# A graph layer's edge part on one core: high and low halves of the means stacked on 128 partitions before they are transposed

**Profiler page.** How to read it: one execution, slowest core, us unless ns; L and a number is a source line. 1 busy time by engine, 2 the same in 40 slices (tenths; PEclk the granted TensorE clock), 3 DMA queues, 4 the chain that set the end, 5 groups by cost and what they waited for, 6 DMA issues and landing times.

```text
span 880.4 us, 32606 instructions
## 1 busy us (share of the span) xinstructions
PE 792.2 (90%) x11466; PEld 734.3 (83%) x11467; DVE 710.4 (81%) x2328; ACT 491.9 (56%) x998; POOL 443.7 (50%) x429
## 2 busy tenths in 40 slices
PE   5588999999999999999999679898988887999996
PEld 4377889999888888889999579898988887999995
DVE  8599979989888878888986088888889887577785
ACT  1144656566655566556656435555555553678775
POOL 3065667777777777777776220000001000678883
PEclk9779999999999999999999979999999999899999
DMA  8345687676667766678764388899997781011111
GB/s 194 94 135 150 182 159 233 206 237 204 206 206 224 215 211 205 204 222 228 202 194 159 101 272 263 276 271 291 275 283 229 222 246 32 13 60 48 59 59 60
DMA packets 170992, 161.40 MB, mean 183 GB/s; under 512 B 111654, under 2 KB 151705, under 8 KB 170830
## 3 DMA queue, kind: packets, MB, share of 16 engines
q1 hardware_dynamic: 152398, 102.18, 42.3%
q0 software_dynamic: 18560, 58.82, 19.5%
HBM read 95.32 MB, written 65.63 MB: 183 GB/s over the span
## 4 chain that ended last, share of the span: by engine, by line
PE 62%; POOL 11%; DVE 8%; DMA 8%; issue 6%; ACT 3%; SPq 0%; ACTq 0%; DVEq 0%; POOLq 0%
PE ps L840 22%; PE ps L785 16%; POOL sorted_rows L530 8%; PE ps L892 8%; DMA sorted_rows<-payload,idx 6%; PE ps L717 6%; PE ps L876 5%; POOL sorted_rows L536 3%; DVE onehot L1135 2%; DVE perm L1045 1%; ACT payload L586 1%; PE ps L734 1%; DVE picked L1033 1%; DVE pre L1030 1%; PE ps L772 1%
## 5 line engine op out<-in xcount | busy, mean ns | idle before, releaser
L530 POOL DMA_INDIRECT sorted_rows<-payload,idx x264 | 300.6, 1139 | 140.2 <-issue 60.7
L785 PE MATMUL ps<-attr_buf,perm 128*128 128x198 bf16 x3168 | 311.7, 256 | 19.6 <-DVE perm L1045 13.4
L785 PEld LDWEIGHTS ps<-attr_buf,perm 128*128 128x128 bf16 x3168 | 289.6, 97 | 38.2 <-issue 19.8
L586 ACT CAST payload<-ps 128x792 bf16<-128x792 f32 x264 | 213.7, 830 | 190.2 <-PE ps L785 160.1
L1045 DVE TENSOR_SCALAR perm<-place_of,pos 128x470 bf16<-128x470 int16 x792 | 240.0, 363 | 19.3 <-PE ps L785 17.6
L1135 DVE TENSOR_SCALAR onehot<-node_of,sup 128x256 bf16<-128x256 int16 x903 | 197.2, 290 | 60.1 <-PE ps L840 28.2
L840 PE MATMUL ps<-sup,onehot 128*128 128x65 bf16 x6192 | 204.2, 195 | 32.9 <-DVE onehot L1135 25.7
L840 PEld LDWEIGHTS ps<-sup,onehot 128*128 128x128 bf16 x6192 | 201.6, 98 | 35.7 <-issue 35.7
L642 ACT ACTIVATE apart<-node_of,sup 128x256 bf16<-128x256 int16 x129 | 65.5, 508 | 112.0 <-PE ps L840 106.7
L565 POOL TENSOR_TENSOR h_low<-pre,h_high 128x500 fp32r<-128x500 f32 x50 | 62.2, 1263 | 114.3 <-ACT pre L666 114.3
L556 POOL TENSOR_TENSOR xs<-xs,b_all 125x256 f32<-125x256 f32 x50 | 35.6, 731 | 138.8 <-DMA xs<-in_x 138.8
(11 more groups left out here) (144 smaller groups left out, 688.0 us busy)
## 6 DMA issues: line engine op xcount, KB each, us to landing
sup<-sorted_rows SPq DMA_DIRECT2D x129, 396.0 KB, 4.0
attr_buf<-in_edge_attr SPq DMA_DIRECT2D x43, 576.0 KB
xs<-in_x SPq DMA_DIRECT2D x10, 560.0 KB
out<-z SPq DMA_DIRECT2D x25, 224.0 KB
x_stage<-in_x SPq DMA_DIRECT2D x47, 112.0 KB
sorted_rows<-payload,idx POOLq DMA_INDIRECT x264
pre<-jump_d SPq DMA_DIRECT2D x1, 1560.0 KB, 10.7
pre<-first_d SPq DMA_DIRECT2D x1, 780.0 KB, 7.4
```

What stands on the lines that cost most here:

```text
L530: pool.indirect_dma_start(out=sorted_rows, out_offset=bass.IndirectOffsetOnAxis(ap=idx[:, n:n + 1], axis=0), in_=payload[s][:, :], in_offs ...
L586: nc.scalar.copy(payload[s][:, :].rearrange("p (r w) -> p r w", w=PART), slots_p[s % PSUM_BUFS]).then_inc(s_pay, 1)
L785: last = nc.tensor.matmul(slot_p[s % PSUM_BUFS][r].rearrange("p (h f) -> p h f", f=PLANE), places, parts[:, :, s * BT + t, :, 1], start=(t ...
```

**Old kernel.**

| | before |
|---|---|
| median of 3 runs | 882.47 us (882.26 to 885.83) |
| profiled execution, its own time | 882.27 us |
| span in the profile | 880.4 us |
| PE busy over the span | 792.2 us (90%) |
| DVE busy | 710.4 us (81%) |
| ACT busy | 491.9 us (56%) |
| POOL busy | 443.7 us (50%) |

**Reference program.**

```python
sums = jax.ops.segment_sum(edge_attr, src, num_segments=n)
counts = jax.ops.segment_sum(jnp.ones((edge_attr.shape[0],)), src, num_segments=n)
edge_attr_agg = sums / jnp.maximum(counts, 1.0)[:, None]
combined = jnp.concatenate([x, edge_attr_agg, u_expanded], axis=1)   # 256 + 64 + 128
h = jax.nn.relu(combined @ W1 + b1)                                  # W1: 448 x 512
x = _layernorm(x + h @ W2 + b2, axis=-1)                             # W2: 512 x 256
```

**Modification.** The two parts of the means are taken before the transpose, from the table of means (nodes on partitions): VectorE copies 125 x 128 values to fp32r (high) and subtracts that copy (low), side by side in `mean_parts`, in a new `split_means` at the start of a step. One transpose of 125 x 128 then puts the high part on partitions 0 to 63 and the low part on 64 to 127. ScalarE copies both to SBUF together. The high part of the 64 rows of W1 is loaded twice, on partitions 0 to 63 and 64 to 127, so one product over 128 partitions gives high by high and high by low; a second over 64 partitions gives the low part of W1 by the high part of the means. The means are written in two lots, with the first two splits between them.

```diff
@@ -232,8 +232,9 @@
         z = [z_both[:, b * 2 * DIM:(b + 1) * 2 * DIM] for b in range(2)]
         w2_raw = z_both[:, :]
         w2r = [sb(f"w2_{part}", [P, KH * DIM], F32R) for part in ("high", "low")]
-        w1er = [sb(f"w1e_{part}", [FEAT, HID], F32R) for part in ("high", "low")]
-        w1e_raw = sb("w1e_raw", [FEAT, HID])[:, :]
+
+        w1er = [sb(f"w1e_{part}", [rows, HID], F32R) for part, rows in (("high", P), ("low", FEAT))]
+        w1e_raw = sb("w1e_raw", [P, HID])[:, :]
         h_ctx = ExitStack()
         sup_pair = [h_ctx.enter_context(nc.sbuf_tensor(f"sup{k}", [P, 2, SLOTS, PART], BF16)) for k in range(PAIR_BUFS)]
         sup = [sup_pair[k // 2][:, k % 2, :, :] for k in range(BODY)]
@@ -241,7 +242,10 @@
         apart = [h_ctx.enter_context(nc.sbuf_tensor(f"apart{k}", [P, 2 * P], BF16)) for k in range(2)]
         h_ctx.close()
         means = sb("means", [P, COLS * FEAT])
-        aggt = [[sb(f"aggt{b}_{part}", [FEAT, NW], F32R) for part in ("high", "low")] for b in range(2)]
+
+        mean_parts = [sb(f"mean_parts{b}", [P, 2, 2, FEAT], F32R) for b in range(2)]
+
+        aggt = [sb(f"aggt{b}", [P, NW], F32R) for b in range(2)]
         h_r = [[sb(f"h{b}_{part}", [P, KH * NW], F32R) for part in ("high", "low")] for b in range(2)]


@@ -265,7 +269,7 @@
         table_p = [bank(k, min(BANK_COLS, BUCKETS - k // 2 * BANK_COLS) * ROW) for k in range(BANKS)]
         h_p = [ps[:, 2 * b * 512:(2 * b + 2) * 512] for b in range(2)]
         y_p = [bank(4 + b) for b in range(2)]
-        aggt_p = [bank(6 + b, NW)[0:FEAT, :] for b in range(2)]
+        aggt_p = [bank(6 + b, NW) for b in range(2)]

         s_fill = sem("s_fill")
         s_const = sem("s_const")
@@ -325,7 +329,8 @@
         s_agg = sem("s_agg")
         s_aggt_p = sem("s_aggt_p")
         s_aggt = sem("s_aggt")
-        s_aggt_lo = sem("s_aggt_lo")
+        s_mean_hi = sem("s_mean_hi")
+        s_mean_lo = sem("s_mean_lo")
         s_h_p = sem("s_h_p")
         s_hsum = sem("s_hsum")
         s_h = sem("s_h")
@@ -450,7 +455,8 @@
                                  ).then_inc(s_sup[k], 16)

             super_turn(0)
-            sp.dma_start(w1e_raw, w1[DIM:DIM + FEAT, :]).then_inc(s_w2, 16)
+            for half in range(2):
+                sp.dma_start(w1e_raw[half * FEAT:(half + 1) * FEAT, :], w1[DIM:DIM + FEAT, :]).then_inc(s_w2, 16)
             sp.dma_start(w2_raw.rearrange("p (k n) -> p k n", n=DIM), w2.rearrange("(k p) n -> p k n", p=P)
                          ).then_inc(s_w2, 16)
             for k in range(X_PARTS):
@@ -540,12 +546,13 @@
             assert zeroed == CLEARS


-            pool.wait_ge(s_w2, 2 * 16)
+            pool.wait_ge(s_w2, 3 * 16)
             for high, whole in ((w1er[0], w1e_raw), (w2r[0], w2_raw)):
                 nc.gpsimd.tensor_copy(high[:, :], whole).then_inc(s_w_hi, 1)
-            for n, (low, whole, high) in enumerate(((w1er[1], w1e_raw, w1er[0]), (w2r[1], w2_raw, w2r[0]))):
+            for n, (low, whole, high) in enumerate(((w1er[1], w1e_raw[0:FEAT, :], w1er[0][0:FEAT, :]),
+                                                    (w2r[1], w2_raw, w2r[0][:, :]))):
                 pool.wait_ge(s_w_hi, n + 1)
-                nc.gpsimd.tensor_tensor(low[:, :], whole, high[:, :].bitcast(F32), ALU.subtract).then_inc(s_w_lo, 1)
+                nc.gpsimd.tensor_tensor(low[:, :], whole, high.bitcast(F32), ALU.subtract).then_inc(s_w_lo, 1)
             pool.wait_ge(s_b2, 16)
             for k in range(X_PARTS):
                 pool.wait_ge(s_xs[k], 2 * 16 * X_PART)
@@ -652,7 +659,7 @@
             def save_aggt(g, b):
                 act.wait_ge(s_aggt_p, g + (1 + PAIR))
                 act.wait_ge(s_h_p, g + 1)
-                nc.scalar.copy(aggt[b][0][:, :], aggt_p[b]).then_inc(s_aggt, 1)
+                nc.scalar.copy(aggt[b][:, :], aggt_p[b]).then_inc(s_aggt, 1)

             def relu(g, b):
                 act.wait_ge(s_hsum, g * 2 + (2 + 4))
@@ -858,23 +865,25 @@
             pe.sem_inc(s_y, 2)

             def transpose_means(g, b):
-                pe.wait_ge(s_aggt_lo, g + 1)
+                if g >= 2:
+                    pe.wait_ge(s_aggt, g - 1)
+                pe.wait_ge(s_mean_lo, g + 1)
                 for c in range(2):
-                    at = (g * 2 + c) * FEAT
-                    last = nc.tensor.transpose(aggt_p[b][:, c * NP:(c + 1) * NP], means[0:NP, at:at + FEAT],
-                                               ident[0:NP, 0:NP])
+                    both = mean_parts[b][0:NP, c, :, :].rearrange("p s f -> p (s f)")
+                    last = nc.tensor.transpose(aggt_p[b][:, c * NP:(c + 1) * NP], both.bitcast(F32), ident[0:NP, 0:NP])
                 last.then_inc(s_aggt_p, 1)

             def first_layer_edges(g, b):
-                pe.wait_ge(s_aggt_lo, g + 3)
+                pe.wait_ge(s_aggt, g + 1)
                 if g == 1:
                     pe.wait_ge(s_agg, 6)
                 pe.wait_ge(s_hsum, g * 2 + 2)
                 for k in range(KH):
                     at = k // 2 * 512 + k % 2 * NW
-                    for w_part, part in ((0, 0), (1, 0), (0, 1)):
-                        last = nc.tensor.matmul(h_p[b][:, at:at + NW], w1er[w_part][:, k * P:(k + 1) * P],
-                                                aggt[b][part][:, :], start=(w_part == part == 0), stop=(part == 1))
+                    nc.tensor.matmul(h_p[b][:, at:at + NW], w1er[0][:, k * P:(k + 1) * P], aggt[b][:, :],
+                                     start=True, stop=False)
+                    last = nc.tensor.matmul(h_p[b][:, at:at + NW], w1er[1][:, k * P:(k + 1) * P], aggt[b][0:FEAT, :],
+                                            start=False, stop=True)
                 last.then_inc(s_h_p, 1)

             def second_layer(g, b):
@@ -1142,7 +1151,6 @@

             dve.sem_inc(s_hsum, 4)
             dve.sem_inc(s_z, 4)
-            dve.sem_inc(s_aggt_lo, 2)
             for b in range(2):
                 dve.sem_inc(s_store[b], 32)
             dve.wait_ge(s_table, 1)
@@ -1161,7 +1169,8 @@
             dve.wait_ge(s_rc, BANKS + 1)
             dve.wait_ge(s_w_lo, 2)
             mean_of = means[:, :].rearrange("p (b h f) -> p h b f", h=2, f=FEAT)
-            for k in (6, 7, 0, 1, 2, 3, 4, 5):
+
+            def mean(k):
                 lo, hi, sums = table_bank(k)
                 nc.vector.tensor_tensor(mean_of[:, k % 2, lo:hi, :], sums[:, :, 0:FEAT],
                                         counts[:, k % 2, lo:hi].unsqueeze(2).to_broadcast([P, hi - lo, FEAT]),
@@ -1176,10 +1185,13 @@
                         h_p[b][:, r * 512:r * 512 + 2 * NW].rearrange("p (k c n) -> p k c n", k=2, c=2),
                         both[:, 2 * r:2 * r + 2, :, :], ALU.add).then_inc(s_hsum, 1)

-            def low_means(g, b):
-                dve.wait_ge(s_aggt, g + 1)
-                nc.vector.tensor_tensor(aggt[b][1][:, :], aggt_p[b], aggt[b][0][:, :].bitcast(F32),
-                                        ALU.subtract).then_inc(s_aggt_lo, 1)
+            def split_means(g, b):
+                dve.wait_ge(s_aggt_p, g + (PAIR - 1))
+                two = means[0:NP, bass.ds(g * (2 * FEAT), 2 * FEAT)].rearrange("p (c f) -> p c f", f=FEAT)
+                high, low = mean_parts[b][0:NP, :, 0, :], mean_parts[b][0:NP, :, 1, :]
+                nc.vector.tensor_copy(high, two).then_inc(s_mean_hi, 1)
+                dve.wait_ge(s_mean_hi, g + 1)
+                nc.vector.tensor_tensor(low, two, high.bitcast(F32), ALU.subtract).then_inc(s_mean_lo, 1)

             def moments(g, b, before):
                 dve.wait_ge(s_xb, g * 2 + 2)
@@ -1206,18 +1218,23 @@

             def step(m, s, left=STEPS):
                 g = m * PAIR + s
+                if left > 3:
+                    split_means(g + 3, 1 - s % 2)
                 moments(g, s % 2, m * PAIR + s // 2 * 2)
                 if left > 2:
                     hidden_sum(g + 2, s % 2)
-                if left > 3:
-                    low_means(g + 3, 1 - s % 2)
                 finish_norm(g, s % 2)

-            low_means(0, 0)
-            low_means(1, 1)
+            for k in (6, 7, 0, 1):
+                mean(k)
+            dve.wait_ge(s_agg, 4)
+            split_means(0, 0)
+            split_means(1, 1)
+            for k in (2, 3, 4, 5):
+                mean(k)
+            split_means(2, 0)
             hidden_sum(0, 0)
             hidden_sum(1, 1)
-            low_means(2, 0)
             with dve.Fori(0, PAIRS) as m:
                 for s in range(PAIR):
                     step(m, s)
```

**Estimate beforehand.** TensorE bounded the layers at 4.83 us a step; VectorE would then set 4.5 us. Gains of 7.5 us over 25 steps and 1.5 us at the start, minus about 1 for mutual waits, gave 8 us: 874.5 us, range 870 to 881.

**Outcome.** Change in run time: +1.8%.

| | before | after |
|---|---|---|
| median | 881.96 us (10 runs, 876.79 to 887.72) | 897.58 us (10 runs, 891.36 to 903.39) |
| ratio after to before | | 1.0178, 95% interval 1.0139 to 1.0216 |
| span in the profile | 880.4 us | 895.1 us |
| start of the reciprocal of the counts to the end (the layers) | 138.3 us | 155.2 us |

The change made the kernel 1.8% slower. The last line is taken from the traces: the reciprocal starts at 742.10 us before and at 739.88 us after. The layers alone are 16.9 us longer, more than the whole difference of 15.6 us between the medians. In what follows this stretch, the layers, is the finest measure; it comes from one trace of each kernel.

What follows compares the result with a forecast made beforehand.

Steps and rivals of the forecast that it cites:

- the products come 0.13 us apart, so four fewer take about 0.5 us out: First-layer products on TensorE: four fewer take about 0.5 us off each step, leaving PE alone about 4.35 us.
- VectorE, forecast to set the pace at 4.5 us a step: VectorE in each layer step: 4.2 us of own work, changed by the new split, makes 4.5 us, just above TensorE.
- the forecast of 0.55 to 0.6 us: VectorE's new split: copy and subtraction of 128 columns with the handshake between them take 0.55 to 0.6 us.
- The gain of 7.5 us over the 25 steps: Layer steps: about 0.3 us saved a step with VectorE setting the pace, 7.5 us over 25 steps.
- The start, forecast to gain 1.5 us: Start of the layers: first splits come in after four means instead of transposes waiting for all eight, gaining 1.5 us.
- The way to a slower kernel that the forecast named: VectorE's new subtraction, perhaps copy, held behind GpSimd's long operations: step 4.9 us or more, kernel 884 us; chance of slower 0.06.

**Why the prediction was wrong.**

**The main cause.** The changed kernel takes products of 128 rows and of 64 rows in turn, and TensorE loses about 0.19 us at each change of height. In the chain of waits a product after one of the same height takes 0.12 us, one after another height 0.31 us. A step has eight such changes instead of two. Six more at 0.19 us are 1.1 us, four products fewer at 0.12 us give back 0.5, and the step indeed goes from 4.83 to 5.53 us. The 21 steps from the third pair of transposes to the last all keep this pace and lose 14.8 us; the start loses 1.7 us more and the end 0.4. Together the layers grow from 138.3 to 155.2 us, and the kernel from 881.96 to 897.58 us, 1.8% slower (1.4 to 2.2%).

This was shown by changing the height or the order of the products. The mirrored order has the very same products, and between 765 and 845 us the granted clock was 1.00 in every kernel of the table:

| kernel | changes of height a step | products a step | layers, us | ratio to before (95%) |
|---|---|---|---|---|
| before, 64 rows | 2 | 12 | 138.3 | 1 |
| the change | 8 | 8 | 155.2 | 1.0178 (1.0139 to 1.0216) |
| the same, order mirrored | 4 | 8 | 141.75 | 1.0037 (1.0003 to 1.0070) |
| the same, all 64 rows (one part of the product left out) | 2 | 8 | 136.6 | 0.9967 (0.9932 to 1.0003) |
| the same, all 128 rows (the part low by low added) | 0 | 8 | 133.2 | 0.9937 (0.9902 to 0.9971) |
| before, padded to 128 rows | 0 | 12 | 134.0 | 0.9953 (0.9922 to 0.9983) |

With eight products the layers shorten each time that changes are taken out, from eight to four to two to none. With the same number of changes, twelve products or eight make little difference: 138.3 against 136.6 us with two, 134.0 against 133.2 us with none. The Trainium skill states the rule in "TensorEngine Tiling (Array Packing)", section "Key Properties": "Changing tiling mode (not just tile) drains the TensorE", and under "Available Configurations" it counts 128 rows and 64 rows as two modes. The trace agrees that each change has a price: 0.31 us for a product at each change of height and 0.12 us elsewhere.

**The step of the forecast that failed: "the products come 0.13 us apart, so four fewer take about 0.5 us out".** The distance was measured on twelve products of the same height and carried over to a row of mixed heights, where a product after a change of height takes 0.31 us. The trace of the kernel before already held the warning. TensorE's timeline of it:

```profile
786.80 0.38 PE L864 MATMUL ps<-ident,means 125*64 125x125 f32 x2
787.11 0.38 PE L876 MATMUL ps<-aggt_high,w1e_high 64*128 64x250 f32 x1
```

The first product (L876) starts 0.31 us after the start of the pair of transposes (L864); with the products padded to 128 rows it starts 0.14 us after it. And the 24 of the second layer took 3.02 us, where the same 24 take 2.85 us with no change of height ahead of them. The mean of the group, 0.13 us, hid the dear first product.

**VectorE, forecast to set the pace at 4.5 us a step.** Not in the changed kernel: cast, handshake and subtraction took 0.55 us, at the lower end of the forecast of 0.55 to 0.6 us, and VectorE then waited for TensorE. With all products 128 rows high TensorE did wait for VectorE, 10.8 us in 19 waits, and the steps came 4.79 us apart on average. So the term was right in kind and too small: cast, subtraction and shift grow from 0.82 to 1.38 us a step once they fall together with GpSimd's addition of b2. Leaving this addition out brought them back to 0.77 us, but took only 3.2 us off the layers, since the output stores and GpSimd's other operation then came next. This is a second miss, independent of the first.

**The gain of 7.5 us over the 25 steps.** This would have failed without the switches too. With twelve products at one height the layers took 134.0 us, with eight 133.2 us: four products fewer are worth 0.8 us in all, because other engines stood close behind TensorE. Counted from the third pair of transposes to the last, the steps come 4.83 us apart before, 4.79 with eight products at one height, and 4.63 with twelve: a gain of 0.04 us a step where 0.3 was forecast, so in these steps the kernel with the old split and twelve products is the faster one. The kernel with eight at one height took 873.21 us, inside the forecast range, but 4.2 of the 5.1 us by which its layers are shorter came ahead of these steps and behind them. It is 0.6% faster, not the 0.9% forecast, and most of this gain is also had by padding the old twelve products.

**The start, forecast to gain 1.5 us.** From the start of the reciprocal of the counts to the first product of the second layer it took 11.07 us before and 12.60 us after, a loss of 1.5 us. The forecast had the first transposes of the kernel before wait for all eight means; in its trace they start 1.7 us before the means end, and only VectorE's subtraction waited. Starting on four means brought the first product 0.6 us forward. The products behind it then cost more than that: they run at a granted clock of 0.50, the level of 1.2 GHz, and there a product after another height takes 0.50 us, against 0.21. With all products 128 rows high the same stretch took 8.87 us, 2.2 us less than before: 0.6 us by the earlier first product and 1.6 us behind it, where eight products fewer at 0.21 us would give 1.7.

**The way to a slower kernel that the forecast named**, operations of VectorE held behind GpSimd's, gave 884 us and a small chance. It exists, but hardly acted here: in the changed kernel the cast took 0.22 us on average and the subtraction 0.31, against 0.22 and 0.29 where nothing holds them. What made it slower was not among the ways considered.

What stays open: the runs don't say whether other changes of shape would cost as much, nor how the lost 0.19 us divides between the end of one product and the loading of the next weights. One sign is in the traces: between products of one height the loading of weights starts 0.12 us ahead of its product (803.61 and 803.73 us with all products 128 rows high), at a change of height together with it (both at 818.55 us in the changed kernel). The runs don't say what holds it back.

**What to carry to other kernels.**

Before mixing products of different contraction heights, look at the first product after each change of height in the chain of waits: what it takes above its neighbours is paid at every change, and here one change cost more than one and a half products. Stack operands on more partitions only if all their neighbours get the same height; a padded operand was free here, and padding alone made the old kernel 0.5% faster (ratio 0.9953, 0.9922 to 0.9983). When TensorE's work is cut, price the next engine by how long it takes beside the engines that it will now overlap with, not by its free durations.

**What the runs showed of the hardware.**

- A change between 64 and 128 rows costs about 0.19 us at a granted clock of 1.00 (0.31 against 0.12 us a product), and about 0.29 us at 0.50 (0.50 against 0.21 us).
- A product of 250 columns takes 0.12 us in the chain with 64 rows and with 128 rows alike.
- A change in the number of weight columns costs nothing that shows: with all products 128 rows high, the first one starts 0.14 us after the start of the pair of transposes where these have 64 weight columns (790.32 to 790.46 us, the old kernel padded) and 0.17 us after it where they have 128 (803.36 to 803.53 us, the changed one with all products 128 rows high).
- VectorE's operations with both operands in SBUF, and its cast from SBUF to SBUF, can be held until one of GpSimd's additions ends when they meet: a shift on two columns took 0.64 us and ended at 802.75 us, with the additions at 802.74, and another took 0.16 us where GpSimd was idle. Without the additions of b2 the cast took 0.25 us on average, with them 0.44.
